# A four-layer decoder on one core: the head of the program and the last norm rebuilt

### What is the reference?

```python
# block 1: four layers of linear attention and a feed-forward of 1024
for i in range(4):
    q, k, v = x@Wq[i]+bq[i], x@Wk[i]+bk[i], x@Wv[i]+bv[i]
    Q, K = elu(q)+1, elu(k)+1
    KV, Ksum = sum_s(K*v), sum_s(K)
    a = gelu(gelu((Q*KV/(Q*Ksum+1e-6)) @ Wo[i] + bo[i]))
    x = ln(a + x)
    x = ln(gelu(gelu(x@W1[i]+b1[i]) @ W2[i] + b2[i]) + x)
# block 2: cross-attention, 16 heads of 16, over 77 context rows
# block 3: routed block; top_k picks 128 of 1024 rows of each batch
xs = x[idx]; h = rmsnorm(xs, g1)
att = where(causal, -inf, q@k.T / 4); o = softmax(att) @ v      # 16 heads
x1 = xs + o@W_out.T; h2 = rmsnorm(x1, g2)
out = x.at[idx].set(x1 + (silu(h2@W1.T) * (h2@W2.T)) @ W3.T)
# last norm
x = (x+out - mean) / sqrt(var + 1e-5)
```

### What does the change do?

The diff does these things at once.

- Loads: on the ACT queue all four x tiles follow one another (after x tile 0 and the vectors), and W1 of layer 0 comes behind them; the WO load of layer 0 moves to the SyncE queue.
- DVE's six small operations on the bias vectors become a step `pm`, placed behind `wk:00 xl:00`.
- TensorE begins with `WARM` = 20 products of the 128x128 tile of ones into bank 7, which nobody reads.
- The last norm has a set of buffers for each tile of a batch, and the sum `ss` moves from GpSimd to DVE, in place.
- The mask and the identity are copied to bf16, and each mask tile of 512 columns is one product.
- The four step lists and the bank list are replaced throughout. Near the end, for example, `dn` and `sct` of batch 0 go behind `s` of batch 1.

```diff
 PE_ORDER (start and end)
-    K0:00 K1:00 V0:00 Q0:00 Q1:00 Q0:01 V1:00 K0:01 K1:01 Q1:01 V0:01 V1:01 K0:02 K1:02 Q0:02 K0:03 Q1:02 V0:02
...
-    f.rank:03 ... f.f1:01 f.f2:01 f.oh:10 f.dn:00 f.ga:10 f.sct:00
-    f.ms:10 f.sct:01 f.sct:02 f.sct:03 f.qk:10 f.var:00 f.v:10 f.mask:10 f.var:01 f.s:10 f.mask:11 f.s:11
-    f.tp:10 f.tp:11 f.pv:10 f.pv:11 f.ao:10 f.ms:11 f.f1:10 f.f2:10 f.f1:11 f.f2:11 f.dn:10 f.sct:10 f.sct:11
-    f.sct:12 f.sct:13 f.var:02 f.var:03
+    K0:00 K1:00 K0:01 V0:00 Q0:00 Q1:00 V1:00 K1:01 Q0:01 Q1:01 V0:01 V1:01 Q0:02 K0:02 K1:02 V0:02 V1:02 Q1:02
...
+    f.rank:14 f.rank:15 f.pv:01 f.rank:16 f.rank:17 f.ao:00 f.oh:10 f.ms:01 f.ga:10 f.f1:00 f.ms:10 f.f2:00
+    f.f1:01 f.f2:01 f.qk:10 f.v:10 f.mask:10 f.mask:11 f.s:10 f.s:11 f.dn:00 f.tp:10 f.sct:00 f.tp:11 f.pv:10
+    f.pv:11 f.sct:01 f.sct:02 f.sct:03 f.ao:10 f.ms:11 f.var:00 f.var:01 f.f1:10 f.f2:10 f.f1:11 f.f2:11 f.dn:10
+    f.sct:10 f.sct:11 f.sct:12 f.sct:13 f.var:02 f.var:03
 DVE_ORDER (start and end)
-    wk:00 wv:00 xl:00 wq:00 xl:01 k:00 w1b:00 w1a:00 v:00 q:00 xl:02 k:01 v:01 xl:03 sums:01 q:01 k:02 vdiv:00
-    f.max:11 f.pt:10 f.out:01 f.pt:11 f.o:10 f.o:11 f.x1:10 f.h:11 f.g:10 f.g:11 f.dn:10 f.add:10 f.add:11
-    f.add:12 f.add:13 f.out:02 f.out:03
+    wk:00 xl:00 pm:00 xl:01 wq:00 wv:00 k:00 w1a:00 w1b:00 v:00 q:00 xl:02 k:01 v:01 sums:01 q:01 w2:00 xl:03
+    f.o:10 f.o:11 f.add:01 f.add:02 f.add:03 f.x1:10 f.ss:00 f.ss:01 f.h:11 f.out:00 f.out:01 f.g:10 f.g:11
+    f.dn:10 f.add:10 f.add:11 f.add:12 f.add:13 f.ss:02 f.ss:03 f.out:02 f.out:03
...
+WARM = 20
...
-        final.append(series(work[b], 0, ((f"f_SQ{b}", [P, KC, TW], F32), (f"f_SS{b}", [P, TW], F32), (f"f_Z0{b}", [P, TW], F32),
-                                         (f"f_Z2{b}", [P, TW], F32))))
+        sets = series(work[b], 0, [(f"f_{n}{b}{g}", [P, KC, TW] if n == "SQ" else [P, TW], F32)
+                                   for g in range(BT) for n in ("SQ", "Z0", "Z2")])
+        final.append([sets[3 * g:3 * g + 3] for g in range(BT)])
...
         for w in "kvq":
             load_qkv(0, w)
-        load_w1(0)
+        load_wo(0)
...
-        act.dma_start(XF[:, :, tile_slice(1)], x_in[:, :, tile_slice(1)]).then_inc(s_x[1], 16)
-        act.dma_start(WO[:, :, :].rearrange("p k n -> p (k n)"),
-                      w_qkvo[0:P, 3 * KC * D:4 * KC * D]).then_inc(s_stg["o"], 16)
-        for t in range(2, TILES):
+        for t in range(1, TILES):
             act.dma_start(XF[:, :, tile_slice(t)], x_in[:, :, tile_slice(t)]).then_inc(s_x[t], 16)
+        for w, cols in (("1a", slice(0, FF // 2)), ("1b", slice(FF // 2, FF))):
+            act.dma_start(stgB[:, :].rearrange("p (k n) -> p k n", k=KC)[:, :, cols],
+                          w1[0:P, :].rearrange("p (k n) -> p k n", k=KC)[:, :, cols]).then_inc(s_stg[w], 16)
...
             if step == "square":
-                if g:
-                    fafter(act, "ss", b, g)
-                act.activation(final[b][0][:, :, :], Rf[b][:, g], ACT.Square).then_inc(FS["sqr"], 1)
+                act.activation(final[b][g][0][:, :, :], Rf[b][:, g], ACT.Square).then_inc(FS["sqr"], 1)
             if step == "zguess":
-                Z0, Z2 = final[b][2:]
+                Z0, Z2 = final[b][g][1:]
-                if g:
-                    fafter(act, "out", b, 3 * g)
...
+                dve.wait_ge(s_pool, MASKS)
+                dve.tensor_copy(causal16[:, :], causal[:, :]).then_inc(s_fk, 1)
+                dve.tensor_copy(ident16[:, :], ident[:, :]).then_inc(s_fk, 1)
...
+            if step == "ss":
+                SQf = final[b][g][0]
+                fafter(dve, "sqr", b, g + 1)
+                dve.tensor_tensor(SQf[:, 0], SQf[:, 0], SQf[:, 1], ALU.add).then_inc(FS["ss"], 1)
...
-                pool.tensor_tensor(SSf[:, :], SQf[:, 0], SQf[:, 1], ALU.add).then_inc(FS["ss"], 1)
...
             if step == "mask":
                 for g in range(2):
-                    for h in range(HB):
-                        pe.matmul(two("f.mask", b, n)[:, g, h * P:(h + 1) * P], ident[:, :], causal[:, :], start=(h == 0),
-                                  stop=False)
+                    pe.matmul(two("f.mask", b, n)[:, g].rearrange("p (h k) -> p h k", k=P), ident16[:, :],
+                              causal16[:, None, :].to_broadcast([P, HB, P]), start=True, stop=False)
...
+        for _ in range(WARM):
+            pe.matmul(bank[:, 7, 0:P], ones_inv[:, :], ones_inv[:, :], start=True, stop=True)
         for step, a, b in PE_ORDER:
```

More of the change, by code:

```diff
@@ L79 @@
-    f.col:10 f.tx:12 f.tp:01 f.pv:00 f.pv:01 f.tx:13 f.rank:10 f.ao:00 f.rank:11 f.ms:01 f.rank:12 f.rank:13
-    f.f1:00 f.rank:14 f.f2:00 f.rank:15 f.rank:16 f.rank:17 f.f1:01 f.f2:01 f.oh:10 f.dn:00 f.ga:10 f.sct:00
-    f.ms:10 f.sct:01 f.sct:02 f.sct:03 f.qk:10 f.var:00 f.v:10 f.mask:10 f.var:01 f.s:10 f.mask:11 f.s:11
-    f.tp:10 f.tp:11 f.pv:10 f.pv:11 f.ao:10 f.ms:11 f.f1:10 f.f2:10 f.f1:11 f.f2:11 f.dn:10 f.sct:10 f.sct:11
-    f.sct:12 f.sct:13 f.var:02 f.var:03
+    K0:00 K1:00 K0:01 V0:00 Q0:00 Q1:00 V1:00 K1:01 Q0:01 Q1:01 V0:01 V1:01 Q0:02 K0:02 K1:02 V0:02 V1:02 Q1:02
@@ new lines @@
+    K0:03 O0:00 O1:00 K1:03 O0:01 Q0:03 mean1:00 Q1:03 V0:03 V1:03 O1:01 var1:00 O0:02 O1:02 O0:03 O1:03
+    mean1:01 U0:00 U1:00 U2:00 var1:01 U3:00 U4:00 mean1:02 U5:00 U6:00 D0:00 U7:00 D1:00 var1:02 D2:00 mean1:03
+    U0:01 U1:01 D3:00 U2:01 U3:01 U4:01 mean2:00 D0:01 U5:01 U6:01 U7:01 D1:01 var1:03 D2:01 var2:00 U0:02 U1:02
+    U2:02 U3:02 D3:01 D0:02 U4:02 U5:02 mean2:01 U6:02 U7:02 D1:02 K0:10 K1:10 D2:02 var2:01 U0:03 Q0:10 Q1:10
+    V0:10 V1:10 D3:02 K0:11 U1:03 K1:11 mean2:02 U2:03 U3:03 V0:11 V1:11 var2:02 D0:03 U4:03 U5:03 U6:03 U7:03
@@ new lines @@
+    Q0:11 O0:10 O1:10 D1:03 Q1:11 mean1:10 K0:12 K1:12 V0:12 D2:03 var1:10 D3:03 O0:11 V1:12 O1:11 Q0:12 Q1:12
+    U0:10 U1:10 mean2:03 mean1:11 U2:10 U3:10 U4:10 U5:10 D0:10 var2:03 D1:10 U6:10 U7:10 D2:10 var1:11 D3:10
+    K0:13 Q0:13 K1:13 V0:13 mean2:10 U0:11 Q1:13 V1:13 U1:11 U2:11 var2:10 U3:11 U4:11 U5:11 D0:11 U6:11 D1:11
+    O0:12 O1:12 U7:11 O0:13 O1:13 mean1:12 K0:20 K1:20 D2:11 var1:12 V0:20 D3:11 mean1:13 V1:20 Q0:20 Q1:20
+    U0:12 U1:12 U2:12 mean2:11 var1:13 U3:12 U4:12 U5:12 D0:12 U6:12 U7:12 D1:12 var2:11 U0:13 D2:12 U1:13 D3:12
@@ new lines @@
+    U2:13 U3:13 V0:21 K0:21 K1:21 mean2:12 V1:21 Q0:21 Q1:21 D0:13 var2:12 D1:13 O0:20 O1:20 U4:13 U5:13 U6:13
+    U7:13 mean1:20 O0:21 O1:21 D2:13 var1:20 D3:13 Q0:22 Q1:22 mean1:21 K0:22 K1:22 mean2:13 V0:22 V1:22 U0:20
+    U1:20 U2:20 U3:20 U4:20 var2:13 U5:20 U6:20 D0:20 U7:20 D1:20 var1:21 D2:20 K0:23 D3:20 K1:23 V0:23 U0:21
+    V1:23 Q0:23 Q1:23 U1:21 U2:21 mean2:20 U3:21 U4:21 U5:21 O0:22 O1:22 var2:20 O0:23 D0:21 O1:23 mean1:22
+    D1:21 U6:21 U7:21 D2:21 var1:22 D3:21 V0:30 V1:30 mean1:23 K0:30 K1:30 mean2:21 U0:22 U1:22 Q0:30 Q1:30
@@ new lines @@
+    U2:22 U3:22 var2:21 D0:22 U4:22 U5:22 U6:22 D1:22 U7:22 var1:23 D2:22 K0:31 D3:22 K1:31 Q0:31 Q1:31 mean2:22
+    U0:23 V0:31 V1:31 U1:23 U2:23 var2:22 U3:23 U4:23 U5:23 O0:30 D0:23 O1:30 O0:31 O1:31 D1:23 U6:23 mean1:30
+    K0:32 U7:23 D2:23 var1:30 mean1:31 K1:32 Q0:32 D3:23 Q1:32 V0:32 V1:32 U0:30 U1:30 U2:30 U3:30 U4:30 U5:30
+    mean2:23 D0:30 c.kp:00 U6:30 U7:30 D1:30 var2:23 D2:30 c.kp:01 D3:30 var1:31 c.bp:00 Q0:33 V0:33 K0:33 K1:33
+    V1:33 mean2:30 U0:31 U1:31 U2:31 U3:31 U4:31 Q1:33 D0:31 var2:30 U5:31 D1:31 c.vp:00 O0:32 O1:32 c.vp:01
@@ new lines @@
+    c.vp:02 U6:31 U7:31 c.vp:03 O0:33 mean1:32 D2:31 c.vp:04 var1:32 O1:33 c.vp:10 c.vp:11 c.vp:12 c.vp:13
+    c.vp:14 D3:31 mean1:33 U0:32 U1:32 U2:32 mean2:31 U3:32 U4:32 D0:32 U5:32 U6:32 var1:33 D1:32 U7:32 D2:32
+    var2:31 c.mean0:00 D3:32 U0:33 U1:33 U2:33 c.var0:00 mean2:32 U3:33 U4:33 D0:33 U5:33 U6:33 c.q:00
+    c.mean0:10 c.s:00 U7:33 c.s:01 var2:32 D1:33 c.var0:10 c.s:02 c.q:01 c.fifth:00 D2:33 c.t:00 c.t:01 D3:33
+    c.s:03 c.t:02 c.s:04 c.s:05 c.q:10 c.s:06 c.t:03 c.s:07 c.fifth:01 c.t:04 c.q:11 c.den:00 c.mean0:20
@@ new lines @@
+    mean2:33 c.t:05 c.s:10 c.pv:00 c.s:11 c.t:06 c.t:07 c.fifth:10 c.var0:20 c.s:12 c.den:01 c.s:13 c.t:10
+    c.s:14 c.pv:01 c.q:20 var2:33 c.t:11 c.t:12 c.o:00 c.s:15 c.t:13 c.fifth:11 c.t:14 c.q:21 c.den:10 c.s:16
+    c.s:17 c.o:01 c.mean0:30 c.t:15 c.pv:10 c.t:16 c.t:17 c.s:20 c.s:21 c.s:22 c.var0:30 c.var1:00 c.den:11
+    c.fifth:20 c.pv:11 c.s:23 c.t:20 c.q:30 c.t:21 c.q:31 c.s:24 c.t:22 c.o:10 c.t:23 c.s:25 c.s:26 f.tx:00
+    f.tx:01 c.pv:20 c.fifth:21 c.t:24 c.t:25 c.o:11 c.den:20 c.s:27 c.s:30 f.sc:00 c.t:26 c.t:27 c.s:31 c.s:32
@@ new lines @@
+    c.var1:10 c.den:21 c.fifth:30 c.t:30 c.pv:21 c.s:33 c.t:31 c.t:32 f.sc:01 c.s:34 c.t:33 f.col:00 c.den:30
+    c.fifth:31 c.t:34 c.s:35 f.tx:02 f.tx:03 c.o:20 c.s:36 c.s:37 c.o:21 c.t:35 c.t:36 c.pv:30 c.t:37 f.rank:00
+    f.rank:01 f.rank:02 c.den:31 c.pv:31 f.rank:03 f.rank:04 f.rank:05 f.rank:06 f.rank:07 c.var1:20 c.o:30
```

(61 more changed lines are left out.)

86 lines of the change are left out of this document (50 added, 36 removed).

### What did one profiled run look like?

One profiled execution on the slowest core, in us unless ns is written; L12 is line 12 of the kernel. 1 busy time (PEld: TensorE's weight loads), 2 busy tenths in 40 slices (PEclk: granted clock), 3 DMA queues, 4 the chain that ended last, 5 costly groups with the idle time before them and its releaser, 6 DMA issues.

```text
span 872.3 us, 10788 instructions
## 1 busy us (share of the span) xinstructions
PE 829.6 (95%) x3732; PEld 576.8 (66%) x3736; DVE 699.8 (80%) x1039; ACT 632.9 (73%) x823; POOL 25.1 (3%) x41
## 2 busy tenths in 40 slices
PE   4989999999999999999999999999999999998873
...
DVE  3988769689888878997997998889889878685724
ACT  4898575698898679979879897858867776342513
...
DMA packets 10364, 23.97 MB, mean 27 GB/s; under 512 B 1182, under 2 KB 2120, under 8 KB 9544
## 3 DMA queue, kind: packets, MB, share of 16 engines
...
## 4 chain that ended last, share of the span: by engine, by line
PE 90%; DVE 5%; ACT 3%; issue 1%; DMA 1%; POOL 0%; ACTq 0%; DVEq 0%
PE bank L1255 18%; PE bank L1256 18%; PE bank L1257 18%; PE bank L1279 6%; PE bank L1386 3%; PE bank L1353 3%; PE bank L1283 3%; PE bank L1286 3%; PE bank L1362 3%; PE bank L1373 2%; PE bank L1502 2%; PE bank L1324 1%; PE bank L1435 1%; PE bank L1399 1%; PE bank L1345 1%
## 5 line engine op out<-in xcount | busy, mean ns | idle before, releaser
L806 ACT ACT_TABLE_LOAD x92 | 118.0, 1283 | 1.6
L1255 PE MATMUL bank<-x1l,W1h 128*128 128x512 f32 x256 | 111.3, 435 | 0.2 <-DVE Y L916 0.2
L1255 PE MATMUL bank<-hl,W2h 128*128 128x512 f32 x256 | 109.5, 428 | 0.1
L651 ACT ACTIVATE HF<-bank,allvec 128x512 f32<-128x512 f32 x128 | 83.0, 685 | 34.9 <-PE bank L1257 27.4
L1256 PE MATMUL bank<-hh,W2l 128*128 128x512 f32 x256 | 100.5, 393 | 0.0
L1256 PE MATMUL bank<-x1h,W1l 128*128 128x512 f32 x256 | 100.5, 392 | 0.0
L1257 PE MATMUL bank<-hh,W2h 128*128 128x512 f32 x256 | 100.3, 392 | 0.0
L1257 PE MATMUL bank<-x1h,W1h 128*128 128x512 f32 x256 | 100.3, 392 | 0.0
L1255 PE MATMUL bank<-xl,WAh 128*128 128x512 f32 x192 | 82.6, 430 | 13.5 <-DVE xl L836 11.7
L946 DVE TENSOR_TENSOR hl<-HF,hh 128x1024 fp32r<-128x1024 f32 x64 | 80.4, 1255 | 2.2
L1256 PE MATMUL bank<-xh,WAl 128*128 128x512 f32 x192 | 77.0, 401 | 0.0
...
## 6 DMA issues: line engine op xcount, KB each, us to landing
...
```

What stands on the lines that cost most here:

```text
L651: act.activation(HF[:, j % 2, f % 2], slot(f"U{f}", L, t), ACT.Gelu_apprx_tanh, bias=col(L, "b1", f)).then_inc(S["h"], 1)
L806: act.preload_act_table_set(need)
L1255: pe.matmul(out, wh, l, start=start, stop=False)
```

### How fast was the old version?

| | before |
|---|---|
| time, median of 3 runs | 872.68 us (871.9 to 874.23) |
| the profiled execution: time, span | 874.05 us, 872.3 us |
| mean granted TensorE clock | 0.981 |
| busy: PE, DVE, ACT, POOL | 829.6, 699.8, 632.9, 25.1 us |
| chain that ended last | PE 90%, DVE 5%, ACT 3% |

### What was predicted before the run?

TensorE was taken to bound nearly the whole span, with gains at the head and in the last 60 us. The terms 4 + 8 + 2.9 = 14.9, less 1.5 for new waits, gave 861 us, range 854 to 869.

### Faster or slower?

Run time went down by 2.3%.

| | after |
|---|---|
| time, median of 4 runs | 852.65 us (851.98 to 852.82) |
| ratio to before (median 872.61) | 0.9767, 95% interval 0.975 to 0.9784 |
| the profiled execution: time, span | 851.98 us, 849.9 us |
| mean granted TensorE clock | 0.995 |

The account below looks back on a forecast made before the run.

Parts of the forecast that it names:

- the head: Start of the kernel: first matmul 2 us earlier and about 2.5 from full pace; 4 of 4.5 passed on.
- the routed block: Near the end: cheaper mask tiles, and `dn` and `sct` of batch 0 moved into batch 1's attention; together 8 us saved.
- the last norm: End of the kernel: two buffer sets let ACT and DVE parts overlap, 6.7 us, saving 2.9.
- new waits in the layers: Reordered middle of the kernel: 1.5 us taken off the summed saving for waits the new order opens.
- The pace: Head: 20 idle products bring TensorE's later, faster matmul pace ahead of time, saving about 2.5 us more.
- The masks: Routed block: bf16 products cut a mask tile from 1.78 us to about 0.49; four tiles save 5 of TensorE.
- `dn` and `sct` into the gaps: Routed block: moving about 6 us of batch 0's products into batch 1's attention waits should save more; no separate size given.

### Why was the prediction right in its direction and too small?

The main cause of the 20.0 us saved is that the last products of batch 0 (`dn`, the down product, and `sct`, the scatter of its rows: 7.7 us of TensorE) now run while batch 1's softmax and division hold TensorE up. With them alone put back right ahead of that attention the kernel took 862.93 us, 10.3 more than 852.65; its fastest execution, the one with a trace, took 8.5 more than that of the kernel after. In these two traces, from batch 1's first attention product (`qk`) to its `dn`, the kernel after takes 29.2 us with those 7.7 inside and the other 28.65 without them: inside they cost 0.5. Float32 masks put back alone cost 4.6 (857.22), the idle products at the start taken out alone 2.0 (854.66).

The kernel before had `dn` and `sct` in a somewhat different place, partly inside an earlier wait of batch 1, so these prices are checked against the traces of before and after. The prediction added 4 for the head, 8 for the routed block and 2.9 for the last norm, took 1.5 off for new waits in the layers, and took the sum, 13.4, off the profiled execution (874.05), which was 1.4 above the median; that alone is 1.4 of the miss. The traces differ by 22.4: 4.0 up to the end of layer 0's attention, 2.5 from there to the routed block's gather of batch 0, 13.1 from there to batch 1's `dn`, 2.8 behind it. So two steps failed: the routed block was put 5.1 too low, the layers 4.0.

- **The head: 4 forecast, 4.0 measured, partly by luck.** The first product starts at 10.35 instead of 11.69, 1.3 earlier where 2 was said, and goes at full pace. The pace was put at 2.5; with the idle products taken out it cost 2.0. The two make 3.3. The other 0.7 may come from a stretch at half clock in layer 0's attention, which the sum does not have and which was about 3.5 us long instead of 7; no run shows its price.
- **The masks: 5 forecast.** Right: 4.6, and in the one trace with float32 masks all four stand on the path.
- **`dn` and `sct` into the gaps: the first step that failed.** The prediction gave the whole routed block 8, of which the masks were 5; so 3 were left for moving about 6 us of products into waits that it named and did not add up. In the trace of before they are 7.8 (0.8 and 1.9 for exp, 1.5 for the division, 1.1 and 2.5 in the second norm). After, 2.2 are left, 5.6 less; some 1.7 of that is due to another move, the two `var` products of batch 0, which now stand in the second norm. With the masks at about 4 and the pace of the next point, 3.4, this makes the 13.1. Put back alone, `dn` and `sct` cost 8.5 to 10.3.
- **The granted clock in that stretch was left out of the sum.** The trace of before shows 0.76 from 820 to 834 and 0.66 from 834 to 844; after, it is 1.00 in the corresponding stretch. The same products take less: the 64 of `pv` (probabilities times values) 2.07 instead of 3.62, the 48 of `f1` and `f2` (the first two products of the feed-forward) 6.02 instead of 7.86, 3.4 together. Idle products put into the kernel before, with nothing else changed, gave 3.8 between `qk` and `sct` of batch 1, but 3.8 too in the total, since of the 4.2 won up to the end of layer 0's attention most was given back at two other falls. With `dn` and `sct` put back and idle products in the gaps, the time was 861.17: the granted clock in the gaps was 1.00, and the stretch from `qk` to `dn` took only 0.3 less than without them. So the pace is worth up to some 3.8 against the kernel before, and little where the falls are short. The Trainium skill (TensorE: Matmul & The Clock Gate, Part 1) says that the array's clock is gated by how busy it has been, between 1.2 and 2.4 GHz. The traces agree on the two levels, with 0.50 and 1.00 of the full clock; what makes it fall at one place and not at another no run here shows.
- **1.5 taken off for new waits in the reordered layers: the second step that failed.** The sign was wrong: the stretch from the end of layer 0's attention to batch 0's gather became about 2.5 shorter. A wait of TensorE of 1.9 at 305 to 307 is gone and one of 0.7 is new; the rest stays open, and the new order of the layers was not run apart. Traces of four other kernels with these lists and the idle products reach that gather at 752.3 to 753.8 (753.04 after), so the 2.5 is good to about 1.
- **The last norm: 2.9 forecast, 2.8 measured, right by luck.** The prediction let two ACT parts follow one another and then one DVE part, 6.7 instead of 9.5. DVE's part (2.7) is longer than ACT's (2.0), so one ACT part and two DVE parts follow: 7.3. That saves 2.2. The other 0.6 came ahead of it: from the last `f_dN` to ACT's first `f_Z` it is 7.1 instead of 7.7, where the sum takes 0.68 on DVE instead of 1.26 on GpSimd, and the second square no longer waits for the first sum.
